# Router logits of a graph-attention and routed-FFN kernel: the router as stationary operand, 256 tokens moving, and the result turned back by two transposes

## What was changed

- `logits` makes the logits of 256 tokens with experts on partitions: the router's weights are stationary, the tokens move. ACT copies the result to SBUF (`copy_logits`), and PE turns it by two transposes (`turn_logits`), from which DVE takes the logits. Copy, turn and take stand in unit 0 of the next half block.
- In half block 13 the low parts of the sums are made by DVE, before by POOL; in the other half blocks they stay on POOL. The splits of W1 there stand some units later.
- The high part of the last sums goes to the tile `oT_lo`, and no longer to `r_sb`, which the normalised tokens are stored from; its wait on that store is gone.
- W2 is split after the steps (ACT between the GELUs, POOL after the last probabilities), and the GELUs write to other tiles.
- At the start Wq and Wk have a semaphore each, the loads of x behind the first wait until Wq is in, and statistics, normalisation and splits stand in another order; the turns of units 2 to 12 stand in odd steps.
- The rank products of the routing stand in unit 2, before in unit 0.

```diff
         o_sum = o_sb[:].rearrange("p (k q) -> p k q", k=KC)
-        o_narrow = [s[:, 0:KC * B].rearrange("p (k q) -> p k q", k=KC) for s in (r_sb, oT_lo)]
+        o_narrow = [oT_lo[:, at:at + KC * B].rearrange("p (k q) -> p k q", k=KC) for at in (KC * B, 0)]
         rT_hi, rT_lo = (r_sb[:, i * KC * B:(i + 1) * KC * B].rearrange("p (k b) -> p k b", k=KC) for i in range(2))
...
         w2T = [s[:, 1, 0:FT * D].rearrange("p (f d) -> p f d", f=FT) for s in (xnT_hi, xnT_lo)]
-        pair_slot = [s.rearrange("p (f d) -> p f d", f=2) for s in [slot(ALL + i) for i in range(3)] + [shift_sb[:]]]
+        w2nat = [s.rearrange("p (f d) -> p f d", f=2) for s in [slot(ALL + i) for i in range(3)] + [shift_sb[:]]]
...
+        pair_slot = [edges_sb[:, at:at + KC * B * 4].bitcast(F32) for at in range(0, 3 * CHUNK * W, CHUNK * W)]
+        pair_slot.insert(2, o_sb[:, 0:KC * B])
+        pair_slot = [s.rearrange("p (f b) -> p f b", f=2) for s in pair_slot]
         hT_hi, hT_lo = (s[:].rearrange("p t d -> p (t d)")[:, 16:16 + FT * B].rearrange("p (f b) -> p f b", f=FT)
...
+        logitsT_ps, logits_ps = (route_ps[:, i * B:(i + 1) * B] for i in range(2))
...
+        def logitsT_sb(c):
...
+            return xhat[:, 0] if c <= 10 else slot(ALL)[:, 0:B]
...
         def prep_ps(u):
...
-        wqk_in = sem("wqk_in")
+        wqk_in = [sem(f"wqk_in{i}") for i in range(2)]
         wv_in = sem("wv_in")
...
             load_x(0)
-            sp.dma_start(wqk[0], Wq.rearrange("(k p) d -> p k d", p=P)).then_inc(wqk_in, 16)
-            sp.dma_start(wqk[1], Wk.rearrange("(k p) d -> p k d", p=P)).then_inc(wqk_in, 16)
+            sp.dma_start(wqk[0], Wq.rearrange("(k p) d -> p k d", p=P)).then_inc(wqk_in[0], 16)
+            sp.dma_start(wqk[1], Wk.rearrange("(k p) d -> p k d", p=P)).then_inc(wqk_in[1], 16)
...
+            sp.wait_ge(wqk_in[0], 16)
             load_x(1)
...
                 g.tensor_tensor(rstd1[:, pair], first_var[:, pair], minus_half[:, pair], ALU.pow).then_inc(first_rstd_made, 1)
+            group_norm(0)
             xn_rest(0)
-            group_norm(0)
             group_norm(1)
...
                     probs_lo(h)
-                if u == 3 and b == HALVES:
-                    sums_lo((b - 3) // 2)
                 if s % 2 == 1 and 2 + s // 2 < UNITS:
...
                     w1_lo(W1_LO_AT.index(s))
-                if b == HALVES and u in (8, 10, 12):
-                    w2_lo(u // 2 - 4)
...
                 pair = slice(2 * p, 2 * p + 2)
-                g.tensor_tensor(w2T[1][:, pair], pair_slot[p], w2T[0][:, pair], ALU.subtract).then_inc(w2_split, 1)
+                g.tensor_tensor(w2T[1][:, pair], w2nat[p], w2T[0][:, pair], ALU.subtract).then_inc(w2_split, 1)
...
                 step(s)
-            w2_lo(FP - 1)
+            for p in range(2):
+                w2_lo(p)
             second_norm(11)
+            for p in range(2, FP):
+                w2_lo(p)
             second_norm(12)
...
                 pe.wait_ge(router_split, c + 1)
+                for k in range(KC):
+                    if k == KC - 1:
+                        pe.matmul(logitsT_ps[0:E], rwT[:, k, 0:E], rT_lo[:, k], start=False, stop=False)
+                    mm = pe.matmul(logitsT_ps, rwT[:, k], rT_hi[:, k], start=(k == 0), stop=(k == KC - 1))
+                    if k < KC - 1:
+                        pe.matmul(logitsT_ps[0:E], rwT[:, k, 0:E], rT_lo[:, k], start=False, stop=False)
+                mm.then_inc(logitsT_ready, 1)
...
+            def turn_logits(c):
+                pe.wait_ge(logitsT_copied, c + 1)
                 for t in range(2):
-                    toks = slice(t * P, (t + 1) * P)
-                    for k in range(KC):
-                        pe.matmul(route_ps[:, t * 2 * E:(t + 1) * 2 * E], rT_hi[:, k, toks], rwT[:, k],
-                                  start=(k == 0), stop=False)
-                        mm = pe.matmul(route_ps[:, t * 2 * E:t * 2 * E + E], rT_lo[:, k, toks], rwT[:, k, 0:E],
-                                       start=False, stop=(k == KC - 1))
+                    mm = pe.transpose(logits_ps[:, t * P:(t + 1) * P], logitsT_sb(c)[:, t * P:(t + 1) * P], ident[:])
                 mm.then_inc(logits_ready, 1)
...
                     scores(s)
-                if s % 2 == 0 and 2 + s // 2 < UNITS:
+                if s % 2 == 1 and 2 + s // 2 < UNITS:
                     prep_turn(2 + s // 2)
...
                     turn_xhat(g)
+                if u == 0 and 4 <= b <= HALVES:
+                    turn_logits(b - 4)
                 if s == ALL + 3:
...
                 i, at = batch_in(b)
-                if u == 0 and i is not None and at == 2:
+                if u == 2 and i is not None and at == 2:
                     ranks(i)
...
             last = len(BATCHES) - 1
+            logits(10)
             hidden(0, 2)
-            logits(10)
+            turn_logits(10)
             hidden(0, 3)
...
                     hidden(b + 1, p)
-                if b == 3:
-                    ranks(2)
+                if b in (3, 6):
+                    turn_logits(11 if b == 3 else 12)
                 if b in (1, 4):
...
                     logits(11 if b == 2 else 12)
-                if b == 7:
-                    ranks(last - 1)
                 if b == 10:
...
                 output(b)
+                if b in (3, 7):
+                    ranks(2 if b == 3 else last - 1)
             last_output(GROUPS_OF_QUERIES - 1)
...
                 at_least(act, xhatT_stored, 32 * 2 * blk)
-                at_least(act, logits_ready, 2 * blk)
+                at_least(act, logitsT_ready, 2 * blk)
                 for k in range(KC):
...
                 act.wait_ge(values_done, ALL)
-                act.wait_ge(xhatT_stored, 32 * 11)
-                act.wait_ge(logits_ready, 11)
+                act.wait_ge(attn_ready, 2 * 12)
                 copy(o_narrow[0], attn2_ps[:].rearrange("p (k w) -> p k w", k=KC)[:, :, 0:B]).then_inc(o_hi_out, 1)
...
                 at_least(act, xhat_turned, c)
+                at_least(act, logits_ready, min(c, 11))
                 if c == 10:
...
                 at_least(act, xhatT_stored, 32 * c)
-                at_least(act, logits_ready, c)
+                at_least(act, logitsT_ready, c)
                 copy(rT_hi, rT_ps).then_inc(router_hi_out, 1)
...
+            def copy_logits(c):
+                act.wait_ge(logitsT_ready, c + 1)
+                if c > 10:
+                    act.wait_ge(w2_split, FP)
+                copy(logitsT_sb(c), logitsT_ps).then_inc(logitsT_copied, 1)
...
                             prep_norm(m)
-                    if 2 + s // 2 < UNITS:
-                        prep_hi(2 + s // 2)
+                if s % 2 == 1 and 2 + s // 2 < UNITS:
+                    prep_hi(2 + s // 2)
                 if 0 <= s - SHIFT_AT < ALL:
...
                     router_hi(group_in(b))
+                if u == 0 and 4 <= b <= HALVES:
+                    copy_logits(b - 4)
                 i, at = batch_in(b)
...
                     w1_hi(W1_HI_AT.index(s))
-                if b == HALVES and u in (4, 6, 8, 10):
-                    w2_hi(u // 2 - 2)
...
                 act.wait_ge(w2_in[p], 16)
-                copy(w2T[0][:, 2 * p:2 * p + 2], pair_slot[p]).then_inc(w2_hi_out, 1)
+                copy(w2T[0][:, 2 * p:2 * p + 2], w2nat[p]).then_inc(w2_hi_out, 1)
...
                 at_least(act, hidden_split, FP * (b - 1) + p + 1)
-                if b == 0:
-                    act.wait_ge(w2_split, p + 1)
                 for i in range(2):
...
             router_hi(10)
+            w2_hi(0)
             act.wait_ge(biases_in, 32)
...
                         gelu(b, p)
+                    if b == 0 and 0 < p < FP:
+                        w2_hi(p)
                     if b == 0 and p == 1:
                         last_sums_hi()
+                        copy_logits(10)
                     if p > 0:
                         hidden_hi(b, p - 1)
+                if b in (3, 6):
+                    copy_logits(11 if b == 3 else 12)
                 if b in (0, 2):
...
                 lo(o_narrow[1], attn2_ps[:].rearrange("p (k w) -> p k w", k=KC)[:, :, 0:B], o_narrow[0]).then_inc(o_split, 1)
...
+            def sums_lo(blk):
...
+                dve.wait_ge(attn_ready, 4 * blk)
+                for k in range(KC):
+                    dve.wait_ge(o_hi_out, KC * blk + k + 1)
+                    lo(o_wide[1][:, k], o_sum[:, k], o_wide[0][:, k]).then_inc(o_split, 1)
...
                 dve.wait_ge(logits_ready, c + 1)
-                both_parts = route_ps[:, 0:4 * E].rearrange("p (t h e) -> p t e h", t=2, h=2)
+                both_parts = logits_ps.rearrange("p (t h e) -> p t e h", t=2, h=2)
                 v.tensor_reduce(logits_sb[:, i % 2, 2 * at:2 * at + 2], both_parts, AX.X, ALU.add) \
...
                     drop(b // 2 - 1)
-                if s % 2 == 1 and 2 + s // 2 < UNITS:
```

(45 more changed lines are left out.)

## What the kernel has to compute

```python
def _L0_gnn_ref(neuron_states, adjacency, Wq, Wk, Wv):
    q = neuron_states @ Wq.T
    k = neuron_states @ Wk.T
    v = neuron_states @ Wv.T
    mask = adjacency.T
    scores = jnp.where(mask, q @ k.T, NEG)
    attn = jax.nn.softmax(scores, axis=1)
    attn = jnp.where(mask, attn, 0.0)
    return attn @ v

def _L0_ffn_ref(x, router_w, w1, b1, w2, b2):      # E = 64, K = 2, CAP = 256, FFN = 1024
    logits = jnp.einsum('th,eh->te', x, router_w)
    probs, idx = jax.lax.top_k(jax.nn.softmax(logits, axis=-1), K)
    ...
    h = jax.nn.gelu(jnp.einsum('nh,fh->nf', buf, w1) + b1, approximate=False)
    y = jnp.einsum('nf,hf->nh', h, w2) + b2
    ...

x = x + _L0_gnn_ref(_layernorm(x), adj, Wq, Wk, Wv)
x = x + _L0_ffn_ref(_layernorm(x), router_w, w1, b1, w2, b2)
```

## Where the time went without the edit

| | before |
|---|---|
| time, median of 3 runs | 724.61 us (723.06 to 724.67) |
| profiled execution: its own time, its span | 724.07 us, 722.3 us |
| mean granted TensorE clock | 0.993 |
| PE busy | 701.1 us, 97% |
| DVE busy | 507.3 us, 70% |
| POOL busy | 345.8 us, 48% |
| ACT busy | 341.2 us, 47% |
| PE on the chain that ended last | 86% |

### One profiled run, no edit

The page is one execution under the profiler, slowest core; times in us unless marked ns, Lnnn a source line. Parts: engine busy times, 40 slices in busy tenths (PEclk is TensorE's granted clock), DMA queues, the critical chain, the costliest instruction groups (busy, mean ns, idle before and its releaser), DMA issues.

```text
span 722.3 us, 11442 instructions
## 1 busy us (share of the span) xinstructions
PE 701.1 (97%) x4062; PEld 608.8 (84%) x4062; DVE 507.3 (70%) x959; ACT 341.2 (47%) x636; POOL 345.8 (48%) x336
## 2 busy tenths in 40 slices
PE   5899999999999999999999999999989899999998
PEld 4668888888888888888888888889978799999998
DVE  5996676767676688778788787778775444465645
ACT  2656444444443444434534344444565546465563
POOL 3769475745747365753847465663876200000000
PEclk9999999999999999999999999999999899999999
DMA  8011101120111102120111102112132722222111
GB/s 274 22 29 34 52 20 43 34 84 23 31 56 64 44 20 73 34 78 22 37 45 63 58 19 74 33 45 74 59 103 75 245 89 74 88 75 88 59 44 45
DMA packets 32073, 45.70 MB, mean 63 GB/s; under 512 B 3984, under 2 KB 17040, under 8 KB 32016
## 3 DMA queue, kind: packets, MB, share of 16 engines
q1 hardware_dynamic: 32016, 44.97, 19.4%
HBM read 31.33 MB, written 13.63 MB: 62 GB/s over the span
## 4 chain that ended last, share of the span: by engine, by line
PE 86%; DVE 4%; issue 3%; POOL 3%; DMA 1%; ACT 1%; SPq 1%; POOLq 0%; DVEq 0%; ACTq 0%
PE attn_ps L632 13%; PE attn_ps L633 13%; PE attn_ps L634 13%; PE score_ps L632 12%; PE score_ps L634 12%; PE score_ps L633 12%; POOL pT_lo L568 2%; DVE ring L1181 1%; PE qr_ps L765 1%; PE qr_ps L767 1%; PE qr_ps L766 1%; DMA xhatT_out<-r_sb 1%; PE max_ps L632 1%; PE shift_ps L632 1%; PE shift_ps L634 1%
## 5 line engine op out<-in xcount | busy, mean ns | idle before, releaser
L568 POOL TENSOR_TENSOR pT_lo<-ring,pT_hi 128x512 fp32r<-128x512 f32 x163 | 211.2, 1302 | 196.8 <-ACT ring L990 196.6
L989 ACT ACTIVATE pT_hi<-ring 128x512 fp32r<-128x512 f32 x169 | 106.2, 628 | 245.3 <-DVE ring L1286 219.0
L1181 DVE SCALAR_TENSOR_TENSOR ring<-edges_sb,score_ps 128x512 f32<-128x512 uint8 x169 | 115.7, 684 | 107.5 <-PE score_ps L634 99.2
L632 PE MATMUL score_ps<-qT_hi,xnT_hi 128*128 128x512 f32 (+1 forms) x470 | 169.0, 360 | 2.0 <-DVE ring L1181 1.4
L634 PE MATMUL score_ps<-qT_hi,xnT_lo 128*128 128x512 f32 (+1 forms) x470 | 166.7, 355 | 0.0
L633 PE MATMUL score_ps<-qT_lo,xnT_hi 128*128 128x512 f32 (+1 forms) x470 | 166.6, 354 | 0.0
L632 PE MATMUL attn_ps<-pT_hi,xn_hi 128*128 128x512 f32 (+1 forms) x364 | 142.5, 391 | 1.5 <-POOL pT_lo L568 1.5
L633 PE MATMUL attn_ps<-pT_lo,xn_hi 128*128 128x512 f32 (+1 forms) x364 | 137.3, 377 | 0.0
L634 PE MATMUL attn_ps<-pT_hi,xn_lo 128*128 128x512 f32 (+1 forms) x364 | 137.0, 376 | 0.0
L632 PEld LDWEIGHTS score_ps<-qT_hi,xnT_hi 128*128 128x128 f32 x470 | 89.1, 190 | 17.8 <-issue 4.1
L990 ACT ACTIVATE ring<-ring 128x512 f32<-128x512 f32 x169 | 104.1, 616 | 0.0
(11 more groups left out here) (198 smaller groups left out, 1045.3 us busy)
## 6 DMA issues: line engine op xcount, KB each, us to landing
edges_sb<-in_edges SPq DMA_DIRECT2D x26, 256.0 KB, 2.7
xhatT_out<-r_sb SPq DMA_DIRECT2D x26, 256.0 KB, 2.4
edges_sb<-in_edges SPq DMA_DIRECT2D x13, 320.0 KB, 2.9
x<-in_x SPq DMA_DIRECT2D x13, 256.0 KB, 2.8
x_out<-x SPq DMA_DIRECT2D x13, 256.0 KB, 2.0
qT_hi<-xhatT_out SPq DMA_DIRECT2D x13, 256.0 KB, 2.6
qT_lo<-xhatT_out SPq DMA_DIRECT2D x13, 256.0 KB, 3.0
ring<-x_out SPq DMA_DIRECT2D x13, 256.0 KB, 4.9
```

The lines of the kernel that those rows point to most:

```text
L568: g.tensor_tensor(pT_lo[:, h % 3], slot(h), pT_hi[:, h % 3], ALU.subtract).then_inc(probs_split, 1)
L632: pe.matmul(out_ps, lhs[0], rhs[0], start=start, stop=False)
L989: a.activation(pT_hi[:, h % 3], slot(h), ACT.Exp, scale=1 / TINY).then_inc(exp_hi_out, 1)
L1181: v.scalar_tensor_tensor(out=slot(s), in0=edges_here, scalar=1.0, in1=score_ps[s % 2][:], op0=ALU.subtract, op1=ALU.add).then_inc(masked, 1)
```

## On the chip

Run time went up by 1.6%.

| | before | changed kernel |
|---|---|---|
| time, median | 723.84 us (722.45 to 724.67) | 735.83 us (730.96 to 737.82) |
| ratio, 95% interval | | 1.0158 (1.0102 to 1.0213) |
| profiled execution: its own time, its span | 724.07 us, 722.3 us | 736.97 us, 735.2 us |

The kernel is 1.6% slower, by 12.0 us. The page of the changed kernel: busy time with share of the span, then the waits of PE over the whole span (us in total, times, longest).

The account below looks back on a forecast made before the run. The prediction took PE to bound the kernel, busy 701 of 722 us. It summed 724.6 - 14.5 (savings) + 16.3 (new waits) + 10 (slow clock) = 736 us, range 724 to 744.

Parts of the forecast that it names:

- The wait in odd half blocks: At half blocks 5, 7, 9 and 11 PE waits 3.7 us each for ACT's copy behind the exponentials: 14.6 us added.
- even half blocks: In these half blocks PE's scores cover ACT's copy of the logits, so no wait was added.
- Half block 13: The new order of logits before values adds about 1.7 us in this half block.
- The half clock: If each long wait on PE is followed by some 5 us at half clock, 10 us more are added.
- the last sums' wait on a store: Without it, a 3.2 us wait of PE goes, and 3.1 us lost to slow clock behind it.
- The low sums of half block 13: Made on DVE, they end PE's 2.6 us wait on POOL and about 2 us of slow clock.
- the later split of W2: The split of W2 stays off the path; no time was put on it.
- The logits themselves: Four matmuls and two transposes take about 0.7 us a group instead of 0.9 us; 13 groups save 2.6 us.
- The start: The changes at the start of the kernel give about 1 us.

## Afterwards

### Why the prediction of a slower kernel was right, and which of its terms were off

**Main cause.** The kernel is 12.0 us slower (723.84 to 735.83 us) because TensorE's program turns the logits at the start of a half block (13 steps of the attention loop, a step being one unit of keys), ahead of the values, and ScalarE's program has the copy that it needs behind the two exponentials of the same step. In an odd half block those exponentials hang on scores that TensorE has just made: mask, maximum and shift on VectorE, two exponentials, copy. TensorE stood idle for 16.9 us in six waits, and five of them were followed by a stretch at half clock. With the copy moved ahead of the exponentials, and nothing else, the kernel took 713.87 us: the whole loss is in the order of two calls. That the predicted 736 us lie so close to the median of 735.83 us is in part luck. Errors of single terms cancelled, as told below, and the four executions of the changed kernel spread over 6.9 us.

**The wait in odd half blocks.** The prediction put this wait at 3.7 us in half blocks 5, 7, 9 and 11. The profile shows 3.29 us at each of them; reckoned from where TensorE's next matmul could have started (200.21 us at half block 5) to the turn (203.74 us) it is 3.5 us. The prediction held even half blocks free of it, as TensorE's scores cover the copy. That was right, but for a wait of 0.24 us in half block 12: VectorE there shifts before it masks, so that at half block 6 the copy began at 250.63 us, while TensorE was at the scores until 251.4 us.

**Half block 13.** Here, right behind the last scores, the wait was put at about 1.7 us, for which the prediction names no row. It was 3.5 us. Of the waits this is the term that was mis-sized: VectorE came late, and ScalarE had two units of exponentials to make before the copy. Timeline of the changed kernel there:

```profile
544.21 1.63 DVE L1412 SCALAR_TENSOR_TENSOR rest<-first,logits_sb 128x384 f32<-128x384 f32 x1
545.87 0.56 DVE L1415 TENSOR_REDUCE best<-rest 128x6 f32<-128x384 f32 x1
546.34 0.68 DVE L1213 SCALAR_TENSOR_TENSOR ring<-edges_sb,score_ps 128x512 f32<-128x512 uint8 x1
546.94 0.68 DVE L1327 TENSOR_TENSOR ring<-ring,shift_ps 128x512 f32<-128x512 f32 x1
...
547.65 0.63 ACT L1011 ACTIVATE pT_hi<-ring 128x512 fp32r<-128x512 f32 x1 [4.09 <-DVE ring L1327]
...
549.90 0.37 ACT L958 ACTIVATE xhat<-qr_ps 128x256 f32<-128x256 f32 x1
...
550.32 0.44 PE L806 MATMUL qr_ps<-ident,xhat 128*128 128x128 f32 x2 [3.53 <-ACT xhat L958]
```

Two routing steps (L1412, L1415) stand on VectorE in front of the last mask, so the shift, the first exponential and the copy all start late. With the copy moved ahead of one step's exponentials, 2.3 us of this wait were left.

**The half clock.** The prediction gave each of the four long waits some 5 us at 0.50 of the clock, the level of 1.2 GHz, and so 10 us lost in all. The trace has 5.6 us at 0.50 behind the first wait and 3.3 to 3.4 us behind each of the other four; half of these together is (5.9 + 4 x 3.4) / 2 = 9.7 us, taking 203.7 to 209.6 us for the first. The sum came out right by luck: the stretches were shorter than forecast, and there was one more of them, as the wait of half block 13 brought one too. That idle time is the cause was shown by filling it: with 14 unused matmuls in front of the turn in each of the five half blocks TensorE came as late to it, the clock stayed at 1.00, and the kernel took 727.92 us, 7.9 us less. The Trainium skill, "TensorE: Matmul & The Clock Gate", section "HAM oscillation — how this bites in real kernels", describes the same pattern for waits on DMA: each wait lets the array go cold, and the next piece of work starts at half speed. Here the wait was on another engine, and the trace agrees, with 0.50 behind five waits of 3.3 to 3.5 us.

**The repairs in front of the FFN.** The prediction took the last sums' wait on a store for 3.2 us of idle time and 3.1 us of slow clock. With that wait put back into the changed kernel it took 742.23 us, 6.4 us more; but its parts were 5.2 us of idle time and 4.9 us at half clock, which cost 2.4 us, so that the sum agrees is in part chance. Between the traces before and after the change, 6.6 us were won at this place. The low sums of half block 13, now on VectorE, were to save 2.6 us of wait and 2 us of slow clock. No run took this part alone; by the two traces 4.7 us were won where it acts (from 23.57 to 18.89 us behind the kernel before). That the later split of W2 would stay off the path was right: behind half block 13 no wait of TensorE in the changed kernel is longer than 0.25 us.

**The logits themselves.** Four matmuls of 256 columns and two transposes for eight narrow matmuls were to save 0.2 us a group, 2.6 us in all. Measured where neither form waits: 0.70 against 0.89 us, 0.20 us a group over eight groups. The kernel with the old form in place of the new, and all else changed, still took 712.22 us, 1.7 us less than the one with the new form and the early copy (713.87 us). In their profiled executions, both at full clock throughout, it is 0.8 us (spans of 710.5 and 711.3 us): the new form wins 1.6 us over the eight half blocks and loses 2.5 us in half blocks 12 to 13, where its remaining wait of 2.3 us lies. Three of its four executions also ran at a mean granted clock a little below 1.00. So one such wait uses up what the new form gives.

**The start.** It was put at 1 us. TensorE spreads the maximum of the first half block 2.4 us earlier in the changed kernel, but 1.05 us of it is gone by the next such mark, and 1.3 us stay. The wait for Wq and Wk fell from 6.7 to 5.6 us, and a wait for the low part of the probabilities grew from 0.6 to 1.1 us. Which of the moved pieces gives and which takes was not separated.

**The sum.** Waits +16.9, slow clock 9.7 - 4.9 = +4.8, old waits -5.8, logits 13 x -0.2 = -2.6 and start -1.3 make +12.0 us, for 12.9 us by the spans. (4.9 us is what the two slow stretches of the kernel before cost: 6.3 us and 3.4 us at a granted clock of 0.51. The logits count 0.2 us for each of 13 groups, measured on eight.) The 0.9 us left over were not traced. The ends of matmuls are modelled in a profile, and the two ways to measure the wait of half block 5, 3.3 and 3.5 us, differ by 0.2 us at one wait.

### What to carry to other kernels

When a result of engine 1 has to go through engine 2 and back to engine 1, look for the copy's place in the program of engine 2, and follow what stands ahead of it back to its own inputs: if they are what engine 1 has just made, the wait is the length of that whole relay, however long ago the data was ready. Put such a small copy ahead of the big operations of its step, or its consumer a step or two later (only the first was run here). And on an engine that bounds the kernel, count a wait together with the slow stretch behind it: here 16.9 us of waiting brought 9.7 us more in the trace, 7.9 us by the medians.

### What the runs showed of the hardware that was not expected

- A matmul of 256 moving columns in the new form takes a slot of 0.12 us; a pair of 128 and 64 columns in the old form takes 0.14 + 0.08 = 0.22 us, though it moves only 192 columns. So two narrow matmuls cost almost twice a wide one (float32r, 128 contracted rows, each with a weight load of its own, which overlaps the matmuls). By the Trainium skill, "TensorE: Matmul & The Clock Gate", section "Back-to-back issue gap", the spacing in a stream of weight loads and matmuls is set by both, about 81 ns at 128 columns and 131 ns at 512. The trace agrees that narrow matmuls are held up by more than their columns, but its figures are higher, 110 ns as the mean of the pair and 230 ns at 512 columns, and the measurement decides.
- The same wait does not always bring the same slow stretch. The four executions of the changed kernel took 730.96, 734.68, 736.97 and 737.82 us at mean granted clocks of 0.995, 0.988, 0.986 and 0.983, so the spread of nearly 7 us goes with the clock. The kernel with the old logits, which has no such wait, ran at 1.00 each time and spread over 0.2 us. The one with 2.3 us of wait left ran at 1.00 once (713.06 us) and at 0.997 or 0.998 three times (713.73 to 714.06 us). Within the one trace, waits of the same 3.29 us were followed by 5.9 us at half clock once and by 3.3 to 3.4 us three times; and in half block 9 TensorE had worked for 1.6 us at full clock after the wait, which ended at 378.76 us, before the clock fell at 380.4 us. In the kernel before, a wait of 2.6 us (542.77 us) was followed by such a stretch as well, from 543.6 to 547.1 us.
